# Issuing the loads of the odd tiles from ScalarE's queue in a graph-convolution score kernel

## What was changed

The loads of tiles 1, 3, ..., 15 leave SP's program. ScalarE issues them on its own queue, all eight ahead of its first activation. SP issues the even tiles, the other inputs and `RT` in the old order. Semaphores, engines and operations of the computation stay.

```diff
--- before.py
+++ after.py
@@ -124,13 +124,11 @@
 
             sp.dma_start(WET[:, 0:half], weights_emb_T[:, 0:half]).then_inc(s_ET[0], 16)
             load(0)
-            load(1)
             sp.dma_start(WET[:, half:], weights_emb_T[:, half:]).then_inc(s_ET[1], 16)
             sp.dma_start(S[:, :], small).then_inc(s_small, 16)
             load(2)
-            load(3)
             sp.dma_start(FT[:, :], item_feat_T).then_inc(s_feat, 16)
-            for t in range(4, TILES):
+            for t in range(4, TILES, 2):
                 load(t)
             for j in range(PAIRS):
                 sp.dma_start(RT[:, j, :, :, :], ratings_T[j]).then_inc(s_RT[j], 16)
@@ -158,6 +156,8 @@
 
         @block.scalar
         def _(act):
+            for t in range(1, TILES, 2):
+                nc.scalar.dma_start(R[:, t, :], R_dram[:, t, :]).then_inc(s_R[t], 16)
             for t in range(TILES):
                 act.wait_ge(s_R[t], 16)
                 if t >= 8:
```

## The program it belongs to

```python
d_u = jnp.clip(1.0 + R.sum(axis=1), 1e-08) ** (-0.5)
d_i = jnp.clip(1.0 + R.sum(axis=0), 1e-08) ** (-0.5)
item_feats = item_feature_matrix @ feat_w + feat_b
fu = d_u[:, None] * user_emb
fi = d_i[:, None] * item_feats
support_u = d_u[:, None] * (fu + R @ fi)
support_i = d_i[:, None] * (fi + R.T @ fu)
user_out = support_u @ gcn_w + gcn_b
item_out = support_i @ gcn_w + gcn_b
return user_out @ item_out.T
```

## Baseline

| what | before |
|---|---|
| time, median of 3 runs | 58.72 us (58.57 to 58.96) |
| the profiled execution's own time | 59.33 us |
| its span | 57.5 us |
| PE (TensorE) busy | 50.3 us, 87% |
| ACT (ScalarE) busy | 27.5 us, 48% |
| DVE (VectorE) busy | 25.4 us, 44% |
| POOL (GpSimd) busy | 15.3 us, 27% |
| SP's queue | 19.72 MB, 86.9% of 16 engines' span |
| ACT's table load | 1.28 us, from 0.72 us |

### Its profile

How to read it: one execution, slowest core, us unless ns; L and a number is a source line. 1 busy time by engine, 2 the same in 40 slices (tenths; PEclk the granted TensorE clock), 3 DMA queues, 4 the chain that set the end, 5 groups by cost and what they waited for, 6 DMA issues and landing times.

```text
span 57.5 us, 1062 instructions
## 1 busy us (share of the span) xinstructions
PE 50.3 (87%) x397; PEld 27.0 (47%) x397; DVE 25.4 (44%) x43; ACT 27.5 (48%) x56; POOL 15.3 (27%) x34
## 2 busy tenths in 40 slices
PE   3999989999699999969899999999999999996000
PEld 1349365334233323343669746554656574961000
DVE  0000405019988985094549180097008807419100
ACT  5306146579999997500003470287028717439000
POOL 2000035263687568439992000000000000000000
PEclk9999999999999999999999999999999999999999
DMA  0798999999999999999999999925991489698990
GB/s 0 199 388 254 375 384 417 411 405 407 400 398 407 398 419 416 423 427 436 414 419 436 431 404 409 394 109 217 400 409 63 191 334 400 275 403 308 382 379 10
DMA packets 5764, 19.78 MB, mean 344 GB/s; under 512 B 640, under 2 KB 1280, under 8 KB 5760
## 3 DMA queue, kind: packets, MB, share of 16 engines
q1 hardware_dynamic: 5760, 19.72, 86.9%
HBM read 13.57 MB, written 6.14 MB: 343 GB/s over the span
## 4 chain that ended last, share of the span: by engine, by line
PE 42%; DMA 21%; SPq 16%; POOL 5%; issue 4%; DVE 3%; ACT 2%; POOLq 0%
DMA R<-ratings 21%; PE PB L426 19%; PE PB L443 17%; SPq L123 12%; DVE Y L320 3%; POOL di L248 3%; PE PB L351 2%; ACT Y L165 2%; PE PB L410 2%; PE PB L398 1%; SPq L132 1%; POOL du L216 1%; SPq L129 1%; SPq L128 1%; SPq L125 1%
## 5 line engine op out<-in xcount | busy, mean ns | idle before, releaser
L165 ACT ACTIVATE Y<-R 128x750 f32<-128x750 f32 x16 | 13.3, 829 | 7.0 <-DMA R<-ratings 6.5
L320 DVE TENSOR_SCALAR Y<-PB,du 128x375 f32<-128x375 f32 x16 | 9.7, 609 | 11.9 <-PE PB L443 11.6
L351 PE MATMUL PB<-R,duEW 128*64 128x375 f32 x64 | 11.8, 488 | 0.0
L426 PE MATMUL PB<-RT,Z 125*64 125x128 f32 (+1 forms) x144 | 11.5, 311 | 0.0
L178 ACT ACTIVATE Y<-PB,du 128x375 f32<-128x375 f32 x16 | 9.2, 573 | 3.2 <-PE PB L443 2.5
L426 PEld LDWEIGHTS PB<-RT,Z 125*64 125x64 f32 x144 | 8.5, 137 | 2.7 <-issue 1.0
L172 ACT COPY U<-PB 128x128 f32<-128x128 f32 (+1 forms) x6 | 1.8, 301 | 15.0 <-PE PB L426 15.0
L274 DVE TENSOR_REDUCE Y<-R 128x750 f32<-128x1500 f32 x5 | 8.5, 1712 | 0.6 <-DMA R<-ratings 0.6
L443 PE MATMUL PB<-Vo,U 64*128 64x375 f32 x32 | 6.8, 501 | 0.0
L443 PE MATMUL PB<-Vs,U 64*128 64x375 f32 x32 | 6.5, 482 | 0.0
L351 PEld LDWEIGHTS PB<-R,duEW 128*64 128x64 f32 x64 | 3.9, 135 | 5.3 <-issue 2.7
(11 more groups left out here) (41 smaller groups left out, 27.3 us busy)
## 6 DMA issues: line engine op xcount, KB each, us to landing
RT<-ratings_T SPq DMA_DIRECT2D x8, 768.0 KB, 17.0
R<-ratings SPq DMA_DIRECT2D x16, 375.0 KB, 8.3
scores<-Y SPq DMA_DIRECT2D x6, 750.0 KB, 4.4
scores<-Y SPq DMA_DIRECT2D x4, 187.5 KB, 3.4
scores<-Y SPq DMA_DIRECT2D x2, 375.0 KB, 3.1
FT<-item_feat_T SPq DMA_DIRECT2D x1, 375.0 KB, 6.9
WET<-weights_emb_T SPq DMA_DIRECT2D x1, 320.0 KB, 3.0
WET<-weights_emb_T SPq DMA_DIRECT2D x1, 256.0 KB, 5.5
```

The costliest lines, as they stand in the source:

```text
L165: nc.scalar.activation(Y[:, t % 8 * ITEMS:(t % 8 + 1) * ITEMS], R[:, t, :], ACT.Identity, accum_out=rsum[:, t:t + 1]).then_inc(s_rsum, 1)
L320: nc.vector.tensor_scalar(scores_out(j, x, 1), PB[SLOTS[n % 3][1]][:, 0:HALF], du[:, 2 * j + 1:2 * j + 2], None, ALU.mult).then_inc(s_Y[1], 1)
L351: last = nc.tensor.matmul(PB[B_G][H * b:H * b + H, 0:HALF], duEW[:, t, :], R[:, t, b * HALF:(b + 1) * HALF], start=(t == 0), stop=(t == TI ...
L426: last = nc.tensor.matmul(bank[H * s:H * s + H, at:at + k * P], Z[:, c, :], RT[0:IC, first:first + k, c, s, :], start=False, stop=(c == CH ...
```

## A guess before measuring

Bound by transfers and ScalarE's in-order pass, nearly equal: tile 4 3.8 us later, then 8 x 0.97 us to tile 11's end at 23.5 instead of 19.6, moving `di` and the end by 3.9 us: 62.6 us, 60.3 to 64.3.

## Timing with the edit

Run time went up by 6.5%.

| what | before | after |
|---|---|---|
| time, median | 58.84 us (58.57 to 59.30) | 62.86 us (62.64 to 65.01) |
| ratio, 95% interval | | 1.0653 (1.0600 to 1.0706) |
| the profiled execution's own time | 59.33 us | 62.69 us |
| its span | 57.5 us | 60.7 us |
| start of `di` in it | 25.80 us | 29.45 us |

The kernel became 6.5% slower. One execution of the kernel after, 65.01 us, ran with a lower mean granted TensorE clock (0.942), and the ratio leaves it out; without it the median after is 62.69 us, 3.85 us above the kernel before (by the medians of the table 4.0 us). The profiled execution of before was itself 0.5 us above its median, and the trace of after has a shorter end behind the last eviction (3.6 us against 4.05), so the two spans differ by less than the medians.

A forecast was written before the change was run, and what follows sets the result against it.

The forecast's parts named there:

- Even sharing of the transfer engines: Loads: both queues share the engines evenly, so tile 4 lands after some 4,470 KB instead of 2,987, 3.8 us later, near 15.7.
- sharing by packets: Loads: if the queues share by packets rather than bytes, the delay is nearer 5 us.
- ScalarE at 0.97 us per tile: ScalarE's pass from tile 4: about 0.97 us per tile, so tile 11 ends near 23.5 us instead of 19.6.
- ScalarE as what carries the delay to `di`: From tile 11's sum, that pair's inverse roots release TensorE's aggregation, then last column sums and `di`, all serial.
- The size of the delay: From tile 11's end through `di` to the kernel's end: everything moves by the same 3.9 us.
- No gain from the early odd tiles: End of ScalarE's pass: the early landing of tile 15 gives back nothing, since ScalarE takes it last.
- a table load ahead of the issues: ScalarE's start: if its 1.28 us table load goes ahead of its issues, the delay is nearer 3 us.

## Looking back

### Why the prediction was right, and which of its steps were not

**The cause.** The change cost 6.5% (58.84 to 62.86 us by the medians of all executions; 3.85 us, to 62.69, without the longest of 65.01), because it puts odd tiles that are wanted late ahead of even tiles that are wanted early. ScalarE sums the tiles strictly in order; tile 4 landed at 15.9 us instead of 11.9, the aggregation of tiles 4 and 5 started 3.64 us later, and the start of the item scales `di` (29.45 against 25.80 us) and the last eviction moved by the same amount. With all loads put back on SP's one queue, but issued in the order that even sharing of two queues gives, the kernel was as slow (1.071 times the kernel before; the changed kernel on the same chip 1.071). So neither the second queue nor ScalarE's issuing makes the loss.

**Even sharing of the transfer engines: right, nearly.** The prediction counted the bytes ahead of tile 4 with equal shares for both queues, 4,470 KB instead of 2,987, and at about 400 GB/s put its landing at 15.7 us. It came at 15.9. Tile 2 agrees: by the same count it now lands when 2,974 KB have moved, and it came at 11.99 us; in the kernel before tile 4, with 2,987 KB, came at 11.90. Up to 15.9 us the trace has 2.52 MB on SP's queue and 2.79 MB on ScalarE's, in 1,083 and 1,042 packets, so the packets were shared more evenly than the bytes; yet tile 4 came 4.0 us later and not the 5 us that the prediction gave for sharing by packets, and why it is nearer to the sum by bytes stays open. The Trainium skill, "DMA: Bandwidth & Descriptors", section "Issuing engines are not separate DMA queues", says that transfers issued by different engines run on the same 16 DMA engines and interleave, and that issuing from several engines saves issue time only. The trace agrees: 389 to 412 GB/s with two queues from 6 to 18 us, 384 to 417 with one from 7 to 19 us.

**ScalarE at 0.97 us per tile: wrong, it is 0.81.** The 0.97 us between tiles in the profile of before was about the pace of the transfers (375 KB at 400 GB/s is 0.96 us), read as ScalarE's own. Once tiles lay ready, ScalarE began one every 0.81 us: tile 11 was begun at 21.87 us, 3.2 us later than before, and its sum ended near 22.8, where the prediction had 23.5.

**ScalarE as what carries the delay to `di`: wrong, it is TensorE.** The prediction took ScalarE's pass and the transfers for what binds this stage, and chained the delay through ScalarE's sum of tile 11 and `duEW` (GpSimd's scaled weights) to the aggregation of that pair. The wait for `duEW` that it read there, before 21.52 us in the kernel before, is that of a weight load: `duEW` was complete at 21.17 us, and TensorE itself was at the column sums from 20.97 until the aggregation began. In fact TensorE needs 1.97 us per pair (one aggregation and one set of column sums) and ran from the aggregation of tiles 4 and 5 to the last column sums without a gap, before and after alike: 8.77 of 8.82 us busy before, 8.77 of 8.83 after. When the column sums of four partial tiles were left out, each aggregation waited for `duEW` instead, and `di` started 0.9 us earlier, 0.2 of it from an earlier tile 4; the time fell by only 0.2 us, within its scatter. By ScalarE and GpSimd alone the delay would have been about 2.9 us, since after the change the `duEW` of tiles 10 and 11 was complete at 24.42 us, 2.9 us behind 21.52. It was 3.65 because TensorE keeps the delay of its first pair.

**The size of the delay: close, in part by luck.** A ScalarE pace that was too slow, standing in for TensorE's, gave the prediction's 3.9 us and with it 62.6 us, close to the measured 3.85. With the 0.81 us per tile that ScalarE showed, the same sum gives an estimate of 2.6 us (15.7 + 8 x 0.81 against 19.6 us).

**No gain from the early odd tiles: right.** Tile 15 was summed last, 2.3 us later than before, though ScalarE's queue had brought all its tiles by 18.6 us; that was off the path, since GpSimd then waited 2.34 us for the column sums (0.97 before).

**ScalarE's issuing and table load: off the path here.** The prediction allowed for a table load ahead of the issues. It came behind them and ended at 6.50 us, and the sum of tile 0 still waited 0.50 us for its transfer. With the small inputs moved to ScalarE's queue as well, tile 4 came at 11.66 us, as early as before the change, and the time fell to 60.77 us beside 59.14 for the kernel before. There the issuing showed: ScalarE could not sum until 7.51 us, and `di` was 1.06 us late. With four of its issues moved behind the first two sums `di` was 0.55 us late, most of it from TensorE's waits for transfers that came later (0.33 us at the second part of the weights, 0.15 us at tile 2), and the time was 60.40 us beside 58.94. The rest of these losses is not settled, and none of the three forms with two queues was as fast as the kernel before.

### What to carry to other kernels

Where the transfer rate is already flat, a second issuing queue is a change of order, not of bandwidth: count the bytes that stand ahead of the transfer that is waited for next, on both queues together. Read an engine's own pace only where its input lies ready, since a row of instructions without a marked wait can still go at the pace of the transfers. If a serial stage starts at one arrival and runs gapless from there, the delay of that first arrival is the delay of the end, however early the later pieces come.

### What the runs showed of the hardware that was not expected

TensorE's granted clock fell in some executions of the kernels in which tile 4 came late: its mean went down to 0.921 there, and not below 0.98 in any other. The timeline and the windows of the kernel without the partial column sums, which up to 17 us is the changed kernel (a line of the windows: stretch, its length, busy us and instructions of PE, PEld, DVE, ACT, POOL, granted clock, share and rate of the transfers):

```profile
11.83 0.68 PE L359 MATMUL PB<-R,ones 128*32 128x250 f32 x6 [1.19 <-DMA R<-ratings]
12.44 2.77 PE L351 MATMUL PB<-R,duEW 128*64 128x375 f32 x8
```

```profile
8.00:11.00 3.00, 2.65 (x23) 1.58 (x17) 0.82 (x2) 0.54 (x2) 1.33 (x3) 1.00 1.04 398
11.00:13.50 2.50, 1.67 (x10) 0.68 (x12) 0.00 (x0) 1.69 (x4) 0.00 (x0) 0.75 1.04 395
13.50:15.00 1.50, 1.50 (x6) 0.24 (x2) 0.00 (x0) 0.04 (x1) 1.21 (x3) 0.50 1.03 390
```

TensorE had waited 1.19 us for tile 2, until 11.83 us; then the clock fell, to 0.50, the 1.2 GHz level, from 13.5 to 15.0 us, and eight aggregation matmuls took 2.77 us where they take 1.48 at 1.00. The profiled execution of the changed kernel waited 1.31 us at the same place and kept 1.00, so the same wait does not always bring the drop. In this kernel the drop was over before the aggregation of tiles 4 and 5, which `duEW` released at 19.08 us. In a profiled execution of the changed kernel that took 64.72 us it was not: the clock was 0.50 from 12.5 to 17.2 us, TensorE reached that aggregation only at 20.84 us, 1.9 us after its `duEW`, and `di` started at 31.01 instead of 29.45. The clock is not what made the change slow: an execution of the changed kernel with a mean of 1.00 took 62.64 us.
